# A decoder of two layers in split fp32r: projections of the first layer split too, new engine orders, last products by halves

**Profiler page.** How to read it: one execution, slowest core, us unless ns; L and a number is a source line. 1 busy time by engine, 2 the same in 40 slices (tenths; PEclk the granted TensorE clock), 3 DMA queues, 4 the chain that set the end, 5 groups by cost and what they waited for, 6 DMA issues and landing times. The chain is left out here.

```text
span 273.6 us, 5106 instructions; the slowest of 8 cores (270.6 to 273.6 us)
## 1 busy us (share of the span) xinstructions
PE 256.5 (94%) x1716; PEld 211.8 (77%) x1716; DVE 176.7 (65%) x331; ACT 185.0 (68%) x499; POOL 163.1 (60%) x178
## 2 busy tenths in 40 slices
PE   5789999999998888889999999999999999997995
PEld 5556775489948767778988898899899898896873
DVE  0397897949455455856585756754595484977654
ACT  2068889888855448898876857686858868566320
POOL 1104745675885539898696897677914874041460
PEclk9999999999999999999999999999999999999799
DMA  3979900000000650364356353253039022385002
GB/s 94 289 234 302 338 17 1 2 0 2 0 2 2 174 212 8 119 217 158 116 162 224 88 183 115 68 204 115 1 83 291 16 77 79 94 188 178 1 2 77
DMA packets 9529, 31.02 MB, mean 113 GB/s; under 512 B 1568, under 2 KB 1824, under 8 KB 9504
## 3 DMA queue, kind: packets, MB, share of 16 engines
q1 hardware_dynamic: 9216, 30.17, 35.4%
q10 hardware_dynamic: 288, 0.52, 0.7%
HBM read 30.17 MB, written 0.52 MB: 112 GB/s over the span
## 5 line engine op out<-in xcount | busy, mean ns | idle before, releaser
L1031 POOL TENSOR_TENSOR l_wkq<-raw_kq,l_wkq 128x768 fp32r<-128x768 f32 x32 | 60.8, 1911 | 4.1 <-ACT l_wkq L878 4.1
L1056 POOL TENSOR_TENSOR p_norm<-p_exp,prec 128x512 f32<-128x512 f32 x16 | 17.4, 1090 | 20.2 <-DVE prec L1299 14.5
L1385 PE MATMUL tqp<-l_wo,oT 128*128 128x512 f32 x64 | 26.6, 416 | 0.1
L878 ACT ACTIVATE l_wkq<-raw_kq 128x768 fp32r<-128x768 f32 x32 | 26.3, 847 | 0.2
L1385 PE MATMUL op<-l_wkq,latent_t 128*128 128x512 f32 x64 | 26.1, 408 | 0.2 <-DVE qs L1284 0.2
L1387 PE MATMUL tqp<-l_wo,oT 128*128 128x512 f32 x64 | 25.8, 403 | 0.0
L1386 PE MATMUL tqp<-l_wo,oT 128*128 128x512 f32 x64 | 25.8, 403 | 0.0
L1386 PE MATMUL op<-l_wkq,latent_t 128*128 128x512 f32 x64 | 25.2, 393 | 0.0
L1387 PE MATMUL op<-l_wkq,latent_t 128*128 128x512 f32 x64 | 25.2, 393 | 0.0
L933 ACT ACTIVATE p_exp<-kp,bias 128x128 f32<-128x128 f32 x64 | 22.6, 369 | 1.7 <-DVE bias L1292 1.2
L991 POOL TENSOR_TENSOR qn<-qn,qrec 128x1024 f32<-128x1024 f32 x8 | 15.1, 1902 | 9.9 <-DVE qrec L1137 9.9
(11 more groups left out here) (253 smaller groups left out, 791.2 us busy)
## 6 DMA issues: line engine op xcount, KB each, us to landing
raw_kq<-in_l_w SPq DMA_DIRECT2D x16, 768.0 KB, 5.8
raw_kv<-in_l_w SPq DMA_DIRECT2D x8, 512.0 KB, 14.5
obuf<-in_l_w SPq DMA_DIRECT2D x8, 512.0 KB, 4.3
raw_wo<-in_l_w SPq DMA_DIRECT2D x8, 512.0 KB, 5.0
raw_kq<-in_f_wq SPq DMA_DIRECT2D x3, 256.0 KB, 9.0
raw_kq<-in_f_sc SPq DMA_DIRECT2D x3, 256.0 KB, 9.7
cn<-in_ctx SPq DMA_DIRECT2D x2, 256.0 KB, 6.8
xres<-in_x SPq DMA_DIRECT2D x2, 256.0 KB, 7.7
```

The source lines that it names most:

```text
L878: nc.scalar.activation(kq(group, 0, q * KQ_PIECE, KQ_PIECE), raw_piece(raw_kq, q, KQ_PIECE), ACT.Copy).then_inc(S["kq_high"], 1)
L1031: nc.gpsimd.tensor_tensor(kq(group, 1, q * KQ_PIECE, KQ_PIECE), raw_piece(raw_kq, q, KQ_PIECE), plain(kq(group, 0, q * KQ_PIECE, KQ_PIECE) ...
L1056: nc.gpsimd.tensor_tensor(pn[:], pe_[:], spread(prec[:], P), ALU.mult).then_inc(S["p_normed"], 1)
L1385: nc.tensor.matmul(out, stationary[0], moving[0], start=first, stop=False)
```

**Old kernel.**

| what | value |
|---|---|
| time, median of three runs (lowest, highest) | 292.15 us (278.19, 309.11) |
| span of the profiled execution, slowest core (no other time of it is recorded) | 273.6 us |
| spans of all cores | 270.6 to 273.6 us |
| granted TensorE clock, mean of a core | 0.994 to 1.000 |
| TensorE matmul busy | 256.5 us (94%) |
| ScalarE busy | 185.0 us (68%) |
| VectorE busy | 176.7 us (65%) |
| GpSimd busy | 163.1 us (60%) |
| DMA moved | 31.02 MB |

**Computes.**

```python
# x, ctx: (32, 64, 512) float32; _layernorm over the last axis
x = x + _L0_xattn_ref(_layernorm(x), ctx, ctx, Wq, Wk, Wv, Wo, bo, g)
x = x + _L0_ffn_ref(_layernorm(x), A, B, Wr, br)
x = x + _L1_xattn_ref(_layernorm(x), ctx, Wq, Wk, Wv, Wo, q_norm_w, k_norm_w)
x = x + _L1_ffn_ref(_layernorm(x), w_q, scales)

def _L0_xattn_ref(q, k, v, Wq, Wk, Wv, Wo, bo, g):        # linear attention, 8 heads of 64
    qh = softmax(einsum('bcn,oc->bon', q, Wq).reshape(b, 8, 64, -1), axis=-2) * 64 ** -0.5
    kh = softmax(einsum('bcn,oc->bon', k, Wk).reshape(b, 8, 64, -1), axis=-1)
    vh = einsum('bcn,oc->bon', v, Wv).reshape(b, 8, 64, -1)
    context = einsum('bhdn,bhen->bhde', kh, vh)
    out = einsum('bhde,bhdn->bhen', context, qh).reshape(b, 512, -1)
    out = einsum('bcn,oc->bon', out, Wo) + bo[None, :, None]
    return out / max(sqrt(sum(out * out, axis=1)), 1e-12) * g * sqrt(64)

def _L1_xattn_ref(latents, context, Wq, Wk, Wv, Wo, q_norm_w, k_norm_w):   # 32 heads, 8 kv heads of 128
    kv = concatenate([context, latents], axis=1)
    q, k, v = latents @ Wq, kv @ Wk, kv @ Wv              # q and k: RMS norm of each head
    probs = softmax(q @ k.T * 128 ** -0.5)                # kv head g serves heads 4g to 4g+3
    return (probs @ v) @ Wo

def _L1_ffn_ref(A, w_q, scales):                          # w_q in blocks of 32 with one scale each
    return einsum('bsi,oi->bso', A, (w_q - 128.0) * scales)
```

**Modification.**

1. The operands of the layer 0 projections (key and query weights, context and normalised input of both pairs) are split into high (ScalarE) and low (GpSimd) parts, and every projection but chunk j = 0 of pair 0 is done by three fp32r products, the two batches alternating.
2. `x` is loaded ahead of the context, the query weights ahead of the key weights; the second group's query and key weights are loaded earlier.
3. The constants are made inside the main block instead of in a block ahead of it.
4. GpSimd waits after a row statistic until VectorE has done the normalisation that uses it.
5. In layer 1 the products of the high part of the latents come first, and those of the low part behind them wait for it alone (first two groups).
6. The quantised weights get memory of their own and are loaded at group 5; they are converted and split among the attention steps.
7. The last product, residual and store are done by halves of 256 columns.
8. 22 instead of 15 warm-up products, ten more ahead of `queries:1`, and new orders on all four engines.

```diff
+            def products_by_halves(banks, stationary, j, moving, done):
+                for n, (s_part, m_part) in enumerate(((0, 0), (0, 1), (1, 0))):
+                    for b in range(2):
+                        mm = nc.tensor.matmul(banks[b], stationary[s_part][rows(b), j * P:(j + 1) * P],
+                                              moving[m_part][rows(b), :], start=(n == 0), stop=(n == 2))
+                        if n == 2:
+                            mm.then_inc(S[done], 1)
...
             def project_q(p, j):
...
+                if p > 0 or j >= WHOLE_CHUNKS:
+                    pe.wait_ge(S["operand_low"], 2 * p + 4)
+                    products_by_halves(query_banks, x_parts[p], j, q_weight, "q_proj")
+                    return
                 for b in range(2):
                     nc.tensor.matmul(query_banks[b], xn[p][rows(b), j * P:(j + 1) * P], wq_raw[rows(b), :],
                                      start=True, stop=True).then_inc(S["q_proj"], 1)
...
+            def operand_high(k):
+                whole, parts, ready, count = operands[k]
+                act.wait_ge(S[ready], count)
+                nc.scalar.activation(parts[0], whole, ACT.Copy).then_inc(S["operand_high"], 1)
...
+            def operand_low(k):
+                whole, parts, _, _ = operands[k]
+                pool.wait_ge(S["operand_high"], k + 1)
+                nc.gpsimd.tensor_tensor(parts[1], whole, plain(parts[0]), ALU.subtract).then_inc(S["operand_low"], 1)
...
+            def on_constants(count):
+                pe.wait_ge(S["k_exp"], 2 * HC * HP)
+                for _ in range(count):
+                    nc.tensor.matmul(sp_[:, 0:P], same_batch[:], same_batch[:], start=True, stop=True)
+
+            def latent_products(i, out, moving):
+                p = AT_STEP[i][1]
+                if i < 2 * HP:
+                    pe.wait_ge(S["z_high"], p + 1)
+                for c in range(HC):
+                    for part in range(2):
+                        nc.tensor.matmul(out, latent_t[:, c, p, 0, :], moving(part, c), start=(c + part == 0), stop=False)
+                if i < 2 * HP:
+                    pe.wait_ge(S["z_split"], p + 1)
+                for c in range(HC):
+                    mm = nc.tensor.matmul(out, latent_t[:, c, p, 1, :], moving(0, c), start=False, stop=(c == HC - 1))
+                return mm
...
             def y_root(p):
                 pool.wait_ge(S["ystats_ready"], p + 1)
-                at_least(pool, S["yn_ready"], p)
                 inverse_deviation(nc, chain, ymom, yr, consts).then_inc(S["yr_ready"], 1)
+                pool.wait_ge(S["yn_ready"], p + 1)
...
-            def last_residual(k):
-                dve.wait_ge(S["uf_done"], k + 1)
+            def last_residual(k, half):
+                at = columns(half)
+                dve.wait_ge(S["uf_done"], 2 * k + half + 1)
                 dve.wait_ge(S["x_shifted"], k + 1)
-                nc.vector.scalar_tensor_tensor(pair_of(xres, k), fp[k], ur[k][:, 1:2], shifted[k][:], ALU.mult,
-                                               ALU.add).then_inc(S["out_ready"], 1)
+                nc.vector.scalar_tensor_tensor(pair_of(xres, k)[:, at], fp[k][half][:, at], ur[k][:, 1:2],
+                                               shifted[k][:, at], ALU.mult, ALU.add).then_inc(S["out_ready"], 1)
...
-            load_c(0)
             load_x(0)
+            load_c(0)
...
-    output_project:13 attend:14 transpose_probs:15 output_project:14 attend:15 column_sums:0 column_sums:1
-    transpose_u:0 output_project:15 column_sums:2 column_sums:3 transpose_u:1 last_ffn:0 last_ffn:1
+    scores:14 transpose_queries:15 output_project:12 attend:13 scores:15 transpose_probs:14 output_project:13
+    attend:14 column_sums:0 transpose_probs:15 column_sums:1 output_project:14 attend:15 column_sums:2 transpose_u:0
+    column_sums:3 output_project:15 last_ffn:0.0 transpose_u:1 last_ffn:0.1 last_ffn:1.0 last_ffn:1.1
```

More of the change, by code:

```diff
@@ L40 @@
 PIECES = 4
+WHOLE_CHUNKS = 1
 WHOLE_GROUPS = 2
-WARM_PRODUCTS = 15
-LAG = 3
+WARM_PRODUCTS = 22
+F1_GROUP = 5
 ATTENTION_STEPS = L1_KV * HP
@@ L64 @@
[L64 to L68, removed]
@@ new lines @@
+    context_keys:3 transpose_q:1.2.0 transpose_q:1.2.1 mix:1 transpose_low:0 transpose_q:1.3.0 transpose_q:1.3.1
+    ffn_output:0 output:1 transpose_z:0 sum_squares:1 context_project:5.0 context_project:5.1 context_keys:4
+    widen_norm:1 context_project:6.0 context_project:6.1 transpose_y:1 context_keys:5 router_and_low:1 queries:0
+    transpose_low:1 ffn_output:1 context_project:7.0 context_project:7.1 keys_values:0 transpose_z:1 on_constants:10
+    queries:1 transpose_keys:0 keys_values:1 transpose_queries:0 scores:0 keys_values:2 queries:2 context_keys:6
@@ new lines @@
+    context_keys:7 transpose_keys:1 transpose_queries:1 keys_values:3 transpose_keys:2 transpose_probs:0 scores:1
+    transpose_queries:2 queries:3 attend:0 scores:2 transpose_probs:1 output_project:0 transpose_keys:3
+    keys_values:4 queries:4 transpose_keys:4 keys_values:5 transpose_queries:3 attend:1 transpose_probs:2 scores:3
+    queries:5 transpose_queries:4 output_project:1 attend:2 keys_values:6 transpose_keys:5 transpose_queries:5
+    scores:4 queries:6 transpose_probs:3 keys_values:7 scores:5 transpose_keys:6 output_project:2 attend:3 queries:7
@@ new lines @@
+    transpose_queries:6 transpose_probs:4 output_project:3 keys_values:8 queries:8 attend:4 scores:6
+    transpose_probs:5 transpose_queries:7 transpose_keys:7 keys_values:9 queries:9 transpose_keys:8 attend:5
+    output_project:4 scores:7 transpose_queries:8 transpose_probs:6 keys_values:10 output_project:5 queries:10
+    scores:8 transpose_queries:9 transpose_keys:9 attend:6 transpose_probs:7 transpose_keys:10 keys_values:11
+    queries:11 transpose_queries:10 scores:9 output_project:6 attend:7 keys_values:12 transpose_probs:8
@@ new lines @@
+    transpose_queries:11 scores:10 queries:12 transpose_keys:11 keys_values:13 output_project:7 attend:8
+    transpose_keys:12 transpose_probs:9 queries:13 scores:11 output_project:8 transpose_probs:10 attend:9
+    transpose_queries:12 transpose_keys:13 keys_values:14 scores:12 attend:10 output_project:9 transpose_queries:13
+    transpose_probs:11 queries:14 keys_values:15 output_project:10 scores:13 transpose_probs:12 attend:11 queries:15
+    transpose_queries:14 transpose_keys:14 output_project:11 attend:12 transpose_probs:13 transpose_keys:15
@@ L122 @@
-    wo_high:7.1 probs_high:13 exp_scores:14 copy_queries:15 copy_keys:15 attended_high:13 probs_high:14 wo_high:7.2
-    wo_high:7.3 exp_scores:15 attended_high:14 probs_high:15 f1_high:0 f1_high:1 attended_high:15 f1_high:2
-    f1_high:3 u_high:0 u_high:1
+    operand_high:0 operand_high:1 operand_high:2 operand_high:3 exp_k:0.0.0 exp_k:0.0.1 scale_value_output
+    copy_k:0.0.0 exp_q:0.0 operand_high:4 exp_k:0.1.0 exp_k:0.1.1 copy_k:0.0.1 copy_k:0.1.0 exp_q:0.1
+    context_evacuate:0 copy_k:0.1.1 weights:2 context_keys:0 copy_q:0.0.0 exp_k:0.2.0 exp_k:0.2.1 copy_q:0.0.1
@@ new lines @@
+    kq_high:0.0 exp_q:0.2 context_evacuate:1 kq_high:0.1 copy_k:0.2.0 copy_k:0.2.1 exp_k:0.3.0 exp_k:0.3.1
+    operand_high:5 copy_q:0.1.0 copy_q:0.1.1 exp_q:0.3 copy_k:0.3.0 copy_k:0.3.1 exp_k:1.0.0 exp_k:1.0.1
+    copy_q:0.2.0 copy_q:0.2.1 copy_g:0 context_keys:1 copy_k:1.0.0 copy_k:1.0.1 exp_k:1.1.0 exp_k:1.1.1 copy_q:0.3.0
+    copy_q:0.3.1 kq_high:0.2 exp_q:1.0 context_high exp_k:1.2.0 exp_k:1.2.1 square:0 store_output:0 exp_q:1.1
+    weights:3 exp_k:1.3.0 copy_k:1.1.0 exp_k:1.3.1 copy_k:1.1.1 context_evacuate:2 weights:4 copy_q:1.0.0
@@ new lines @@
+    copy_q:1.0.1 context_keys:2 copy_k:1.2.0 copy_k:1.2.1 widen:0 exp_q:1.2 exp_q:1.3 copy_q:1.1.0
+    context_evacuate:3 copy_q:1.1.1 weights:5 copy_k:1.3.0 copy_k:1.3.1 copy_y:0 weights:6 copy_g:1 context_keys:3
+    router_exp:0 copy_q:1.2.0 copy_q:1.2.1 copy_low:0 copy_q:1.3.0 copy_q:1.3.1 context_evacuate:4 kq_high:0.3
+    square:1 kq_high:1.0 store_output:1 widen:1 z_high:0 context_keys:4 context_evacuate:5 kq_high:1.1 copy_y:1
+    context_keys:5 weights:7 context_evacuate:6 router_exp:1 copy_low:1 square_queries:0 context_evacuate:7
@@ L125 @@
+    wo_high:7.0 attended_high:12 f1_high:3 wo_high:7.1 probs_high:13 wo_high:7.2 copy_keys:15 copy_queries:15
+    exp_scores:14 attended_high:13 wo_high:7.3 probs_high:14 exp_scores:15 attended_high:14 probs_high:15
+    attended_high:15 u_high:0 u_high:1
 """
 POOL_ORDER = """
-    layer_rstd:0 context_root:0 normalise_q:0.0 normalise_q:0.1 weights:2 context_root:1 layer_rstd:1
-    normalise_q:0.2 normalise_q:0.3 kq_low:0.0 kq_low:0.1 kq_low:0.2 normalise_q:1.0 normalise_q:1.1 context_root:2
@@ L139 @@
-    query_root:13 key_root:14 normalise_probs:11 kq_low:7.3 normalise_probs:12 key_root:15 query_root:14
-    query_root:15 normalise_probs:13 normalise_probs:14 normalise_probs:15 f1_low:0 f1_low:1 f1_low:2 f1_low:3
-    u_root:0 u_root:1
```

(118 more changed lines are left out.)

239 lines of the change are left out of this document (98 added, 141 removed).

**Outcome.** Slower: a run takes 3.7% more time than it did.

| | before | after |
|---|---|---|
| time, median of six executions each, us | 285.17 (274.04 to 309.11) | 285.92 (285.51 to 286.28) |
| ratio of after to before, 95% interval | | 1.037 (1.025 to 1.050) |
| spans of the eight cores in the profiled execution, us | 270.6 to 273.6 | 265.4 to 267.6 for six cores, 283.1 and 283.6 for two |

The ratio says slower by 3.7%, against a forecast of faster. It sets all six executions of after, in each of which two or more cores were held at a lower clock, against the executions of before without its three long ones (292.15, 292.26 and 309.11 us); the medians of all six, 285.17 and 285.92 us, are nearly the same. The list of cores of the profiled execution after the change shows both kinds side by side.

The account below looks back on a forecast made before the run. TensorE was taken to bound the kernel where most of the change acts (25 to 45 us). Credits of 3.5, 2 and 1 us less under 0.5 us gave about 6 us off 278.19, so 272 us, range 265 to 286.

Parts of the forecast that it names:

- the likeliest time is 272 us: Whole kernel: about 6 us less than the lowest run of before, 278.19 us; chance of over 2% faster 0.50.
- The upper end of 286 us: Whole kernel: top of the range from 265 us, for a median well above its lowest run, as before.
- the chance of slower, 0.15: Whole kernel: chance 0.15 of being slower by over 2%, beside 0.35 for within 2%.
- The rival put forward: Layer 0 projections: 64-row fp32r products do not overlap, splits hold ScalarE back; fourteen chunks lose 4 us, 284 us; no own chance.
- The split projections: Layer 0 keys and queries: fourteen chunks at 0.7 instead of 1.1 us, 5.6 us less, 3.5 credited as ScalarE is nearly full.
- the wait on the last normalisations and the lost clock: Kernel end: most of TensorE's 1.84 us wait for p_norm goes, with part of the 0.92 clock loss; together 2 us.
- the halves and the start-up: Last residual of 0.75 us halved for 0.4 us, earlier store; with the saved start-up 1 us.
- The ten extra products: Added products ahead of `queries:1`: a cost of under 0.5 us.
- the sum: Whole kernel: credits of 3.5, 2 and 1 us, less under 0.5 us of cost, give about 6 us less.

**Why the prediction was wrong.**

The main cause of the measured 285.92 us is the clock, not the program. In each of the six measured executions of the changed kernel one, two or all four pairs of cores were granted 0.81 of the clock for about 158 us from some 92 us on (a mean of 0.895), and such cores took 283 to 284 us where the others of the same executions took 265 to 268. Run again, unchanged, the kernel took 269.52 us with all cores at 1.00, a ratio of 0.979 (0.976 to 0.983) to before. Run a third time, it was held (two or more cores at 0.81 for a long stretch) in 6 of 8 executions, the kernel before in 9 of 11 and a version with the fp32 projections back in 6 of 7. So the measured "3.7% slower" compares held executions of after with free ones of before. That all six of after were held and, by their times, only three of the six of before was luck, as far as these runs show. What sets a hold off stays open: not the version alone, since each of the three had both kinds on one chip, and not the chip alone, since under the same chip number one of 31 executions was held a quarter of an hour before.

- "From the lowest run of before, 278.19 us, the likeliest time is 272 us." This is the step that failed. It took a free clock for granted, although the three known times of before (278.19, 292.15, 309.11 us) lay 14 and 17 us apart, which its trace, taken with all cores at 0.994 or more, does not explain. A held execution costs some 16 us (285.92 against 269.52), so the time has two likely values, 270 and 286 us. The upper end of 286 us "for a median like those of before" named the second value without giving it its weight, and the chance of slower, 0.15, left it out.
- The rival put forward, that the products of the two 64-row batches do not overlap, did not come: a split chunk took 0.81 us and not 1.4.
- The split projections: 0.4 us less for each of fourteen chunks, 5.6 us, of which 3.5 were credited. They brought 1.9 us (first squared queries of layer 1 at 91.9 against 93.8 us with the fp32 projections put back, means of eight cores), and 1.1 us of the time (269.52 against 270.65, on different chips). Both prices in the 0.4 were off. The fp32 chunk was priced by busy time, 1.1 us, which counts its last product to the end although the next chunk has begun by then; back to back a chunk starts 0.96 us behind the last one. The split chunk was put at 0.7 us and took 0.81. So a chunk gains 0.15 us and fourteen gain 2.1, close to what was found. That ScalarE takes a part away (19.34 us busy of 20 between 25 and 45 us) is not needed to explain it, and was not tested.
- The end and the start-up: 2 us were credited for the wait on the last normalisations and the lost clock, 1 us for the halves and the start-up. The tail from the last added output on is 1.4 us shorter (8.8 against 10.2), and everything but the split had gained 1.7 us by the first squared queries. There the normalised input is begun 3.3 us earlier (7.1 against 10.4 us) and the first query projection 1.6 us earlier (9.7 against 11.3), though the first key projection starts 0.4 us later (8.74 against 8.38), behind 22 warm-up products instead of 15. The wait of 1.84 us and the fall to half clock behind it stood on one core of the eight in the trace; the others waited 0.56 to 0.81 us and kept their clock. So the long wait and the lost clock were worth about 1 us, and to that core alone (166.7 against 165.6 us for its attention steps). The slowest core now lies 1.3 us nearer to the mean of the eight (0.7 against 2.0), a part of the gain that was not foreseen as such.
- The ten extra products were entered as a cost of up to 0.5 us. They are a gain: without them TensorE idled 2.53 us, fell to 1.2 GHz (0.50 of the clock on core 2 at 102 us), and the kernel took 270.16 instead of 269.52 us; the cores that fell took 267.4 us, those that did not 266.5. The Trainium skill, "TensorE: Matmul & The Clock Gate", section "What's actually happening", has the clock at 1.2 GHz when the engine has been idle and at 2.4 GHz once it has been busy; the trace agrees.

With a free clock the change brought 5.7 us where the sum said 6. That the two lie so close is luck: the projections were sized too large, the start-up too small, the ten products had the wrong sign, and the spread of the cores was not in the sum.

**What to carry to other kernels.**

Before comparing two programs, look at the granted clock of each core in each execution. Where the times of the old one lie in steps of 15 us that its trace does not explain, expect the same steps in the new one, and give each its chance in the forecast. Compare executions with the same clock, or the undisturbed cores of a disturbed one, which here told the gain (265 to 268 against 270 to 274 us) from the very first trace. Read a milestone on all cores: core 2 alone showed 0.4 us of gain for all that was changed ahead of layer 1 besides the split, where the mean of eight shows 1.7. Price a product by the distance of starts in a back-to-back row, for the old form and the new one alike, and not by busy time over a count.

**What the runs showed of the hardware.**

- A hold at 0.81 of 2.4 GHz takes pairs of cores (0 and 1, 2 and 3, 4 and 5, 6 and 7), not a die: executions had one, two, three or all four pairs held. On the three held cores looked at it began at about 92.3, 92.5 and 94.4 us, not long behind the first 512-column product of layer 1 (88.5, 89.0 and 90.4 us), and ended about 158 us later, with TensorE still busy.
- At 0.81 of the clock a core started 870 matmuls in 158 us instead of 959, so it lost 9% and not 19% (the kernel is only partly bound by the clock of the array), and the whole kernel lost 17 of 266 us.
- In five executions, four of the kernel before and one of the kernel after the change, one or two pairs had means of 0.811 to 0.83 and took 300 to 308 us, as they would if held for nearly the whole time; no trace of such an execution was taken.
